# Powers of the diffusion matrix, its row sums and its bias, moved between the stages of a four-layer graph kernel

**Profiler page.** How to read it: one execution, slowest core, us unless ns; L and a number is a source line. 1 busy time by engine, 2 the same in 40 slices (tenths; PEclk the granted TensorE clock), 3 DMA queues, 4 the chain that set the end, 5 groups by cost and what they waited for, 6 DMA issues and landing times. The chain is left out here.

```text
span 1196.6 us, 16214 instructions
## 1 busy us (share of the span) xinstructions
PE 1160.2 (97%) x5486; PEld 956.6 (80%) x5486; DVE 660.0 (55%) x1527; ACT 564.7 (47%) x1064; POOL 407.3 (34%) x447
## 2 busy tenths in 40 slices
PE   8998899999999999999999999999999999999998
PEld 7873478877777998776988989888788888888886
DVE  5867567755566777767554534545433443343332
ACT  5878545547777676654322222312344244243231
POOL 4438122298658997503620222114210101010000
PEclk8999999999899999999999999999999999999999
DMA  8000000000000000001000000000000100100001
GB/s 335 0 1 0 1 1 0 0 1 1 1 1 1 1 1 1 1 1 36 1 1 1 0 0 0 0 1 31 1 1 1 36 0 0 35 0 9 27 1 36
DMA packets 11958, 16.82 MB, mean 14 GB/s; under 512 B 769, under 2 KB 9730, under 8 KB 11010
## 3 DMA queue, kind: packets, MB, share of 16 engines
q1 hardware_dynamic: 11618, 15.99, 3.8%
q10 hardware_dynamic: 288, 0.16, 0.0%
HBM read 11.95 MB, written 4.19 MB: 13 GB/s over the span
## 5 line engine op out<-in xcount | busy, mean ns | idle before, releaser
L178 POOL CAST HN_hi<-XN 128x512 fp32r<-128x512 f32 x62 | 38.3, 618 | 540.4 <-ACT XN L170 397.3
L1206 ACT ACTIVATE bank<-bank,lstm_bias 128x512 f32<-128x512 f32 (+1 forms) x180 | 108.2, 610 | 42.0 <-PE bank L58 40.7
L170 ACT ACTIVATE XN<-X,shift,rstd 128x128 f32 (+1 forms) x256 | 104.8, 483 | 7.1 <-DVE shift L162 7.0
L56 PE MATMUL bank<-lstm_x_hi,WihT_hi 128*128 128x512 f32 (+1 forms) x208 | 79.8, 384 | 3.2 <-DVE lstm_hs_lo L1257 2.0
L180 POOL TENSOR_TENSOR HN_lo<-XN,HN_hi 128x512 fp32r<-128x512 f32 x62 | 80.1, 1292 | 5.0
L57 PE MATMUL bank<-lstm_x_lo,WihT_hi 128*128 128x512 f32 (+1 forms) x208 | 77.5, 372 | 0.0
L1094 POOL TENSOR_TENSOR lstm_x_lo<-H,lstm_x_hi 128x512 fp32r<-128x512 f32 (+1 forms) x60 | 75.8, 1264 | 4.8
L58 PE MATMUL bank<-lstm_x_hi,WihT_lo 128*128 128x512 f32 (+1 forms) x208 | 77.4, 372 | 0.0
L1915 DVE SCALAR_TENSOR_TENSOR H_lo<-bank,H_hi 128x512 fp32r<-128x512 f32 x64 | 44.3, 692 | 43.0 <-ACT H_hi L1845 42.9
L1601 DVE TENSOR_TENSOR H<-bank,bias_w 128x384 f32<-128x384 f32 x64 | 35.7, 558 | 57.9 <-PE bank L58 57.9
L1484 ACT ACTIVATE Z_hi<-H 128x512 fp32r<-128x512 f32 x16 | 10.1, 632 | 113.9 <-DVE H L1601 113.9
(11 more groups left out here) (309 smaller groups left out, 3391.5 us busy)
## 6 DMA issues: line engine op xcount, KB each, us to landing
out_dram<-X SPq DMA_DIRECT2D x16, 256.0 KB, 2.3
X<-x_dram SPq DMA_DIRECT2D x3, 1024.0 KB, 10.8
H<-adj_dram SPq DMA_DIRECT2D x4, 256.0 KB, 4.4
X<-x_dram SPq DMA_DIRECT2D x2, 512.0 KB, 7.5
AT_raw<-adjT_dram SPq DMA_DIRECT2D x1, 1024.0 KB, 14.6
Wih_raw<-L_WihT_dram SPq DMA_DIRECT2D x1, 1024.0 KB, 16.6
adj<-adj_dram SPq DMA_DIRECT2D x1, 1024.0 KB, 18.6
adj<-adjT_dram SPq DMA_DIRECT2D x1, 1024.0 KB, 4.8
```

What stands on the lines that cost most here:

```text
L56: nc.tensor.matmul(out, w[0], m[0], start=first, stop=False)
L170: last = nc.scalar.activation(XN[s][:, t], X[:, bass.ds(2 * of + s, 1), t].rearrange("p a f -> p (a f)"), ACT.Relu, bias=shift[:, s, t:t + ...
L178: eng.tensor_copy(HN[s][0][:], XN[s][:]).then_inc(ln.hi_ready[s], 1)
L1206: nc.scalar.activation(out[:, 0:w.CC], bank[4 * s + g][:, 0:w.CC], ACT.Tanh if g == G_ else ACT.Sigmoid, bias=lstm_bias[:, 4 * (w.p - 1) + ...
```

**Starting point.**

- time, median of 3 runs: 1202.06 us
- profiled execution, its time: 1198.38 us
- its span: 1196.6 us
- TensorE (PE) busy: 97%
- its weight loads (PEld): 80%
- VectorE (DVE) busy: 55%
- ScalarE (ACT) busy: 47%
- GpSimd (POOL) busy: 34%
- granted TensorE clock, mean: 0.993

**Computes.**

```python
h = relu(layernorm(x)); x = x + L0(h)   # A_hat h, W1, batch norm, relu, W2, batch norm
h = relu(layernorm(x)); x = x + L1(h)   # two aggregations with Wg0 and Wg1, then LSTMs over windows of 1 to 4 nodes
h = relu(layernorm(x)); x = x + L2(h)   # eight diffusion steps
h = relu(layernorm(x)); x = x + L3(h)   # three products with adj * adj
# L2:
h = x @ fc_in_w.T + fc_in_b
w_eff = w * clip(d, 0, 1) @ w.T
dt = 1 / 8
for _ in range(8):
    f = sigmoid(alpha) * 0.5 * (adj @ h - h) + h @ w_eff - h + x0
    h = h + dt * f
```

**Patch.** P is built by GpSimd already in the first stage, between the splits of the aggregation (its loop over pairs is unrolled for that), and adj is loaded earlier. The transpose of P is put where AT will lie and copied to its later place in the W2 stage. The first tile of P squared moves to the start of the W2 stage, and the other three go to the first three quads of the next stage. The row sums p1 move from the LSTM to that stage. Two of the four tiles of P cubed move into the last pair of the second layer's graph part: one in three pieces between its products, one behind its last product. The sixteen products that sum p2 are spread over five steps of the LSTM's p=1 part. The bias of the diffusion is made by ScalarE (scaling by p2), GpSimd (first addition) and VectorE (p1), each in four parts, where VectorE made all of it.

```diff
@@ first stage, gpsimd
+                Pdiag = rowsum_diag
+                def alphas():
+                    pool.wait_ge(s_sig, 2)
+                    nc.gpsimd.tensor_scalar(alpha_half[:], alpha_half[:], 0.5 * DT, None, ALU.mult).then_inc(s_P, 1)
+                    nc.gpsimd.tensor_scalar(alpha_all[:], alpha_all[:], 0.5 * DT, None, ALU.mult).then_inc(s_P, 1)
+                    pool.wait_ge(s_P, 2)
+                    nc.gpsimd.tensor_scalar(diag_col[:], alpha_half[:], -1.0, 1.0 - DT, ALU.mult, ALU.add).then_inc(s_P, 1)
+                    pool.wait_ge(s_P, 3)
+                    pool.wait_ge(s_bc, 1)
+                    for t in range(NT):
+                        nc.gpsimd.tensor_scalar(Pdiag[:, t], ident[:], diag_col[:, t:t + 1], None, ALU.mult).then_inc(s_P, 1)
+                def P_rows(t):
+                    if t == 0:
+                        pool.wait_ge(s_adj, 32)
+                    nc.gpsimd.tensor_scalar(Pn[:, t], adj[:, t], alpha_half[:, t:t + 1], None, ALU.mult).then_inc(s_P, 1)
+                    nc.gpsimd.tensor_tensor(PT_first[:, t], AT_raw[:, t], alpha_all[:], ALU.mult).then_inc(s_P, 1)
+                def P_diagonal(t):
+                    pool.wait_ge(s_P, 3 + NT + 2 * t + 2)
+                    for part in (Pn, PT_first):
+                        blk = part[:, t, t * P:(t + 1) * P]
+                        nc.gpsimd.tensor_tensor(blk, blk, Pdiag[:, t], ALU.add)
                 ln_split(pool, ln, 0, 1, s_agg, 1)
-                with pool.Fori(0, PAIRS - 2) as q:
+                for q in range(PAIRS - 2):
                     ln_split(pool, ln, 1, q + 1, s_agg, 2 * q + 2)
                     ln_split(pool, ln, 0, q + 2, s_agg, 2 * q + 3)
+                    if q == 0:
+                        alphas()
+                    elif q <= NT:
+                        P_rows(q - 1)
+                        if q > 1:
+                            P_diagonal(q - 2)
+                P_diagonal(NT - 1)
                 ln_split(pool, ln, 1, PAIRS - 1, s_agg, 2 * PAIRS - 2)
@@ W2 stage: scalar, gpsimd, tensor
                 for b in range(B):
                     bn1(b)
+                    if b == 2:
+                        act.wait_ge(s_pow, 1)
+                        nc.scalar.activation(P2f[:, 0], bank[7][:], ACT.Copy)
...
+                nc.gpsimd.tensor_copy(PTf[:], PT_first[:]).then_inc(s_jhi, 1)
+                pool.wait_ge(s_pow, 1)
+                pool.wait_ge(s_jhi, 1)
...
+                for k in range(NT):
+                    last = nc.tensor.matmul(bank[7][:], Pn[:, k, 0:P], PT_first[:, k], start=(k == 0), stop=(k == NT - 1))
+                last.then_inc(s_pow, 1)
@@ third stage: scalar, tensor, vector
                 normed(0)
-                power_out(0)
-                ln_std(act, ln, 0)
                 normed(1)
                 power_out(1)
+                ln_std(act, ln, 0)
                 ln_apply(act, ln, 0, 0)
+                power_out(2)
+                normed(2)
                 ln_apply(act, ln, 1, 0)
-                normed(2)
-                power_out(2)
+                power_out(3)
                 normed(3)
-                power_out(3)
...
                 for i in range(QUADS):
-                    power_tile(i)
+                    if i < NT - 1:
+                        power_tile(1 + i)
...
+                nc.vector.tensor_reduce(p1[:], Pn[:], AX.X, ALU.add)
                 add(0)
@@ second layer, graph part: tensor, scalar
+                def cube_part(u, begin, end):
+                    for k in range(begin, end):
+                        last = nc.tensor.matmul(bank[u][:], Pn[:, k, u * P:(u + 1) * P], P2f[:, k], start=(k == 0), stop=(k == NT - 1))
+                    if end == NT:
+                        last.then_inc(s_cube, 1)
                     wg0(q, 1)
+                    if not left:
+                        cube_part(0, 0, 2)
                     agg2(q, 0)
                     if left:
                         agg1(q + 1, 1)
+                    else:
+                        cube_part(0, 2, 3)
                     agg2(q, 1)
                     wg1(q, 0)
...
                 all_pairs(pe, pair)
+                cube_part(0, 3, NT)
                 wg1(PAIRS - 1, 1)
+                cube_part(1, 0, NT)
...
                 agg2_hi(PAIRS - 1, 1)
+                act.wait_ge(s_cube, 1)
+                act.wait_ge(s_t1, 2 * PAIRS)
+                nc.scalar.activation(P3_first[:].rearrange("p t f -> p (t f)"), bank[0][:], ACT.Copy)
                 H_out(PAIRS - 1, 0)
                 H_out(PAIRS - 1, 1)
@@ LSTM: tensor, scalar, vector
-                    if k == 5 + STEPS:
-                        p2_sums()
+                    elif k == 2 + STEPS:
+                        pe.wait_ge(s_Q, STEPS + 1)
+                        p2_sums(range(0, 4))
+                    elif 2 + STEPS < k < 7 + STEPS:
+                        p2_sums(range(3 * (k - STEPS) - 5, 3 * (k - STEPS) - 2))
...
+                for n, (w, i) in enumerate(turns):
+                    if n == spans[0].ITERS:
+                        act.wait_ge(s_p2, 1)
+                        nc.scalar.activation(P3f[:, 1], bank[1][:], ACT.Copy).then_inc(s_p2c, 1)
                     turn(w, i)
...
-                        nc.vector.tensor_reduce(p1[:], Pn[:], AX.X, ALU.add).then_inc(s_p1, 1)
@@ third layer: tensor, scalar, gpsimd, vector
-                for u in range(NT):
+                for u in (2, 3):
                     cube_tile(u)
-                    for b in range(H_EARLY + 3 * u, H_EARLY + 3 * u + 3):
+                    for b in range(6 * u - 8, 6 * u - 2):
                         h_turn(b)
...
+                for t in range(NT):
+                    nc.scalar.activation(bias_w[:, t], M_and_R[:, 2, :, 1], ACT.Identity, scale=p2[:, t:t + 1]).then_inc(s_b, 1)
...
+                for t in range(NT):
+                    pool.wait_ge(s_b, t + 1)
+                    nc.gpsimd.tensor_tensor(bias_w[:, t], bias_w[:, t], M_and_R[:, 0, :, 1], ALU.add).then_inc(s_b0, 1)
...
                 y_lo(0, 0)
+                for t in range(NT):
+                    dve.wait_ge(s_b0, t + 1)
+                    last = nc.vector.scalar_tensor_tensor(out=bias_w[:, t], in0=M_and_R[:, 1, :, 1], scalar=p1[:, t:t + 1],
+                                                          in1=bias_w[:, t], op0=ALU.mult, op1=ALU.add)
+                last.then_inc(s_b, 1)
                 y_lo(0, 1)
```

More of the change, by code:

```diff
@@ L101, in graph_stack_kernel @@
         diag_col = sb(top, "diag_col", [P, NT])
+        p1 = sb(top, "p1", [P, NT])
+        p2 = sb(top, "p2", [P, NT])
         XN = [sb(top, f"XN{s}", [P, NT, D]) for s in range(2)]
@@ L246, in graph_stack_kernel @@
         AT_raw = nc.alloc_sbuf_tensor_at("AT_raw", [P, NT, N], f32, offset=AT_at + 4 * NT * N)
+        Pn = adj
+        PT_first = nc.alloc_sbuf_tensor_at("P_transposed_first", [P, NT, N], f32, offset=AT_at)
         bias_g0 = sb(l1, "bias_g0", [P, NT, D])
@@ L286, in graph_stack_kernel @@
             s_al = sem(c, "alpha_rows_loaded")
+            s_adj = sem(c, "adj_both_ways_loaded")
+            s_sig = sem(c, "alpha_sigmoid_ready")
+            s_P = sem(c, "diffusion_matrix_parts_ready")
             s_lw = sem(c, "later_matrices_loaded")
@@ L330, in _ @@
                     load_x(1 + q, 4 * q, 4)
-                sp.dma_start(AT_raw[:], d["adjT"]).then_inc(s_lw, 16)
+                sp.dma_start(AT_raw[:], d["adjT"]).then_inc(s_adj, 16)
+                sp.dma_start(adj[:], d["adj"]).then_inc(s_adj, 16)
                 sp.dma_start(wih_raw[:], d["L1_WihT"]).then_inc(s_lw, 16)
                 sp.dma_start(whh_raw[:], d["L1_WhhT"][:, 1:SKIPS]).then_inc(s_lw, 16)
-                sp.dma_start(adj[:], d["adj"]).then_inc(s_lw, 16)
                 sp.dma_start(wT[:], d["L2_wT"]).then_inc(s_lw, 16)
                 sp.dma_start(fc_n[:], d["L2_fc"]).then_inc(s_lw, 16)
-                sp.wait_ge(s_lw, 96)
+                sp.wait_ge(s_lw, 64)
             @block.gpsimd
@@ L467, in _ @@
                 a = rows["alpha"][0]
-                nc.scalar.activation(alpha_half[:], vec[:, a:a + NT], ACT.Sigmoid)
+                nc.scalar.activation(alpha_half[:], vec[:, a:a + NT], ACT.Sigmoid).then_inc(s_sig, 1)
                 act.wait_ge(s_al, 16)
-                nc.scalar.activation(alpha_all[:], alpha_all[:], ACT.Sigmoid)
+                nc.scalar.activation(alpha_all[:], alpha_all[:], ACT.Sigmoid).then_inc(s_sig, 1)
                 def agg_hi(q, s):
@@ L582, in graph_stack_kernel @@
         Z1_at = nc.sbuf_top
-        Pn = adj
         PTf = nc.alloc_sbuf_tensor_at("P_transposed", [P, NT, N], f32, offset=Z1_at)
@@ L596, in graph_stack_kernel @@
             s_jhi = sem(c, "matrix_hi_ready")
-            s_P = sem(c, "diffusion_matrix_parts_ready")
-            Pdiag = XN[0]
+            s_pow = sem(c, "first_P_squared_tile_done")
             block = c.enter_context(nc.Block())
@@ L620, in _ @@
```

(101 more changed lines are left out.)

4 lines of the change are left out of this document (removed).

**Estimate beforehand.** The prediction took TensorE, 97% busy, to bound the kernel. Its terms, -3.7 - 4.7 + 2.8 = -5.6 us, took 1202 us to a forecast of 1196.5 us, range 1192 to 1202.

**Effect.** The kernel now needs 1.1% less time.

The changed kernel takes 1188.53 us (median of 4 runs, 1187.71 to 1190.99) against 1201.13 us of the kernel before in the same session: a ratio of 0.989, 95% interval 0.9867 to 0.9912, or 12.6 us less. The profiled executions differ by less, 1196.6 to 1185.9 us of span (10.7 us): the one of before was quicker (1198.38 us) than its timed median.

What follows compares the result with a forecast made beforehand.

Steps and rivals of the forecast that it cites:

- The spread sums: In the LSTM: spreading the p2 sums and one more ScalarE copy come to about zero.
- GpSimd's work on P in the first layer: Building P beside the first layer's splits: row scaling 6.18 us over four pairs, splits expected in time, nothing charged.
- The third layer's opening: After the LSTM: two cube tiles and 2.64 us of VectorE bias work leave the stretch, counted as -4.7 us.
- The border into the LSTM: Two moved cube tiles: the first fills waits, net +0.9 us; the second, after the last product, net +1.9.
- The first tile of P squared: Moved to open W2: 0.3 us charged there; next stage loses 3.60 us, perhaps 0.4 more; together -3.7 us.
- The way to slower: GpSimd's 20 us of P work delays HN some 2 us in five pairs, P3 copy delays last H; near 1206 us; slower 0.07.

**Why the prediction was wrong.**

The change was forecast to bring 5.6 us and brought 12.6 (0.989, 0.9867 to 0.9912). The direction was right, the size too small. The main cause of the outcome is that three stretches which TensorE or its clock ended got shorter: the third layer's opening by 4.7 us (of which the border into the LSTM takes back 2.1), the third stage of the first layer by 4.0 and the LSTM by 3.5, together 10.1 of the 10.7 us by which the traces of before and after differ. The other stretches nearly cancel: 2.4 us more up to W2 (1.7 for GpSimd's work on P, 0.5 for the tile in front of W2), 1.5 less in W2, 0.5 and 0.9 less in the second layer and at the end. The opening and the third stage were forecast nearly to size. The LSTM was put at nothing; its 3.5 us are half of the 7.0 by which the forecast was off, and the main cause of the miss.

- **The spread sums "come to about zero".** This is the step that failed. The sums of p2 were counted as work of TensorE, which is much the same in one piece (4.04 us) or in five. But behind the 4.04 us of one-column products the granted clock stood at 0.50, so 13 gate products took about 0.43 us a step in place of 0.23, some 2.6 us, and a wait of 0.75 us for H, behind VectorE's reduction of p1, went with them; the stretch of the LSTM was 255.0 us and became 251.4. With the sums back in one thin run the clock fell again and the stretch took 253.0 us; with the same run made 128 columns wide the clock stayed up and it took 251.6. (The kernels took 1192.19 and 1188.01 us, but 3.1 us of the first one's longer trace are falls elsewhere.) With this part alone in the kernel before, the time went from 1202.14 to 1198.51 us. The row was there to be read: the granted clock by stretches, 0.61, 0.50 and 0.75 between 312 and 321 us, in a kernel whose mean was 0.993.
- **GpSimd's work on P in the first layer, no charge.** This term failed too, the other way. The prediction priced the scaling of P's rows, spread over four pairs of batches. What delayed a split was another piece of that work, 4.5 us for alpha and the diagonal blocks in one go. From the first aggregation product to the end of W1 TensorE takes 70.0 us in the two traces without this work and 71.6 to 71.7 in the six with it, whether or not the clock falls there: 1.7 us.
- **The third layer's opening, -4.7 us.** Right to 0.1 us (20.6 to 15.9), and for the reason given: with two tiles fewer, VectorE's additions end it. With the four tiles back it took 20.3 us at full clock although the bias stayed off VectorE; with the two tiles gone and the bias back on VectorE it took 21.8. Both parts are needed. In that last kernel, an arrangement that neither before nor after has, the 2.64 us of a bias part became 5.94 beside GpSimd, and the kernel took 1198.81 us.
- **The border into the LSTM, +2.8 us.** Measured +2.1 in the traces: the tile there takes the place of idle time and the border behind it is 0.7 us.
- **The first tile of P squared, -3.7 us.** The third stage became 4.0 us shorter, as forecast (3.6, perhaps 0.4 more), and the first W2 product came 0.5 us later for the tile (0.3 was charged): the mechanism was right. With that tile put back, the kernel took 1196.45 us and the stage 24.1 us again. Not forecast was the clock in W2, worth 1.5 us in the trace of after. All three traces in which TensorE idles 4.9 us ahead of W2 show a fall there, and two of the five with the tile in that place; that the tile keeps the clock up isn't shown.
- **The way to slower**, a late HN in each of five pairs, a late last H and 1206 us, came true in one pair only, with the 1.7 us above.

What stays open: the medians moved by 1.9 us more than the two traces. The 0.9 us at the end can't be put down to the change, for with the LSTM part alone in the kernel before the end took 635.8 us too, in code that is that of before. Falls of the clock come and go between the runs of one kernel (its runs lie 3 to 5 us apart) and between kernels in stages that they share. Undone one by one, the parts cost 3.7, 6.3, 7.9 and 10.3 us, the last in another session, and so more in sum than the change brought; in each of their traces 3 to 5 us are falls of the clock, most of them in stages that the edit left alone, and how many an edit brings elsewhere can't be told from one trace each. Whether the cube tiles in the border keep the clock up there is only suggested: of the three traces without them two show a fall between 258 and 282 us, of the five with them none.

**What to carry to other kernels.**

Read the granted clock by short stretches, not as the mean: a TensorE that is busy all the time can run at half speed behind a run of very thin products, and making those products wider at the same weight loads, or setting them apart between wide ones, gives the time back. When work is moved into idle time, price the engine next to it too: here two cube tiles made an opening shorter only because the bias left VectorE as well. Look for the longest piece of the moved work and not only at its mean load: 4.5 us of GpSimd in one go between two splits cost 1.7 us, while the rest of that work, spread over later pairs, made no split late. And a price read where GpSimd is still can more than double where it works, for VectorE instructions with two operands in SBUF.

**What the runs showed of the hardware.**

- Towards the end of runs of 3.63 and 4.04 us of products of one column, at 3.00 of 3.00 us busy, TensorE's clock fell to half (products of 512 columns at 0.63 in place of 0.39 us); after 3.73 us of the same products with 128 columns it was at 1.00.
- A scalar_tensor_tensor of 128x384 with both operands in SBUF took 0.61 us alone and up to 2.96 us beside GpSimd; additions of 128x512 with one operand in PSUM took 0.68 us either way.
- The same instructions showed the clock at half in one kernel and at full in another. In all eight traces there was one of two falls, either in the first aggregation (18 to 24 us, three traces) or where W2 opens (93 to 102 us, five traces), never both. The falls where W2 opens cost 1.5 to 2.9 us; those in the first aggregation cost nothing in sum (71.6 to 71.7 us for the stretch with or without), as TensorE waited less behind them for HN_lo, the lo part of the layer norm (0.6 in place of 1.4 us). Why it is the one or the other wasn't tried.
